# Attention whose two chunks of heads accumulate into one 128-row tile, written out with its steps laid over six turns

## The diff under test

The two chunks go into one tile of 128 rows. Each head still has a slot of 32 rows shared with one head of the other chunk: its values are put into columns 0 to 15 or 16 to 31 of zeros, and both products accumulate in PSUM. The denominators accumulate likewise, with a half of ones in place of `ones`. Reciprocal and multiply then take 128 columns in place of 256, and the output projection is one matmul in place of two. Its result goes to bank 6 in place of bank 4. GpSimd copies the values in four pieces a turn in place of one. The loop is written out (`unrolled`, shown above), with lags up to five in place of three. `qk` waits for an earlier `add` (`s.x1`), since both use bank 6.

```diff
-                sp.wait_ge(s.zero, 3)
+                sp.wait_ge(s.zero, 2)
...
-                for chunk in range(NC):
-                    for tile_at in range(HC):
+                for tile_at in range(HC):
+                    for chunk in range(NC):
                         h = HC * (tile_at % 2) + 2 * chunk + tile_at // 2
-                        sp.dma_start(WoP[HP * tile_at:HP * tile_at + HD, chunk, :],
-                                     a["L2_gnn_Wo_T"][h * HD:(h + 1) * HD, :]).then_inc(s.w, 16)
+                        at = HP * tile_at + HD * chunk
+                        sp.dma_start(WoP[at:at + HD, :], a["L2_gnn_Wo_T"][h * HD:(h + 1) * HD, :]).then_inc(s.w, 16)
...
-        s = sems("att", "zero qk_ps qk score top ex pT pTa vp pv inv ot y x1")
+        s = sems("att", "zero half0 half1 qk_ps qk score top ex pT pTa vp pv inv ot y x1")
         SW = HEADS * T
         EXS = EXP[:, 0:2 * SW].rearrange("p (a n) -> p a n", a=2)
         PTA = EXP[:, 2 * SW:4 * SW].rearrange("p (a n) -> p a n", a=2)
+        VP = EXP[:, 4 * SW:4 * SW + 2 * HEADS * HP].rearrange("p (a h d) -> p a h d", a=2, h=HEADS)
+        SUMS = EXP[:, 5120:5120 + 2 * HP].rearrange("p (k d) -> p k d", k=2)
         QKS = WA
-        OT, INV = WC, WD
-        VP = EXP[:, 4 * SW:4 * SW + 2 * HEADS * HP].rearrange("p (a h d) -> p a h d", a=2, h=HEADS)
+        OT = WC[:, :, 0:T]
+        INV = WD[:, :, 0:T]
+        NUM, DEN = PS[7][:, 0:T], PS[7][:, T:2 * T]
+        OUT = PS[6][:, 0:H]
         NEGMAX = lb("NEGMAX", [P, 2, HEADS])
         with nc.Block() as block:
             @block.gpsimd
             def _(pool):
                 pool.memset(VP, 0.0).then_inc(s.zero, 1)
+                pool.memset(SUMS, 0.0).then_inc(s.half0, 1)
+                pool.wait_ge(s.half0, 1)
+                for k in range(2):
+                    pool.memset(SUMS[:, k, HD * k:HD * (k + 1)], 1.0).then_inc(s.half1, 1)
                 pool.wait_ge(s.zero, 1)
 
                 def vp(i, par, half):
-
                     reused(pool, s.pv, i, 2)
-                    pool.tensor_copy(VP[:, par, :, 0:HD], cols(VAL, i, H).rearrange("p (h d) -> p h d", h=HEADS)
-                                     ).then_inc(s.vp, 1)
-                pipelined(pool, B, [(1, vp)])
+                    at = VP[:, par].rearrange("p (c k m) d -> p c k m d", c=2, k=2)
+                    val = cols(VAL, i, H).rearrange("p (c k m d) -> p c k m d", c=2, k=2, m=2)
+                    for k in range(2):
+                        for c in range(2):
+                            pool.tensor_copy(at[:, c, k, :, HD * k:HD * (k + 1)], val[:, c, k]).then_inc(s.vp, 1)
+                unrolled(B, [(3, vp)])
 
             @block.tensor
             def _(pe):
                 def qk(i, par, half):
                     reused(pe, s.qk, i, 1)
+                    if i >= 5:
+                        pe.wait_ge(s.x1, i - 4)
                     for at, wt in enumerate((WqP, WkP)):
                         for c in range(NC):
                             last = pe.matmul(tile(PS[6], at * NC + c), wt[:, c * HC:(c + 1) * HC, :].rearrange("p h d -> p (h d)"),
@@ -982,11 +993,11 @@
                     last.then_inc(s.qk_ps, 1)
 
                 def scores(i, par, half):
-
                     pe.wait_ge(s.qk, i + 1)
-                    reused(pe, s.ex, i, 1, 2)
                     for j in range(HC):
                         rows = slice(HP * j, HP * (j + 1))
+                        if i >= 1 and j % 2 == 0:
+                            pe.wait_ge(s.ex, 2 * (i - 1) + j // 2 + 1)
                         for c in range(NC):
                             last = pe.matmul(tile(PS[j], c), QKS[rows, par, c * T:(c + 1) * T],
                                              QKS[rows, par, (NC + c) * T:(NC + c + 1) * T], start=True, stop=True)
@@ -995,41 +1006,34 @@
 
                 def transpose(i, par, half):
                     for k in range(2):
-                        if not isinstance(i, int) or i >= 1:
-                            pe.wait_ge(s.pTa, 2 * i)
-                            if not isinstance(i, int) or i >= 2:
-                                pe.wait_ge(s.x1, i - 1)
+                        if i >= 1:
+                            pe.wait_ge(s.pTa, 2 * (i - 1) + k + 1)
                         pe.wait_ge(s.ex, 2 * i + k + 1)
                         for n in range(4):
                             last = pe.transpose(tile(PS[4 + k], n), tile(EXS[:, par], 4 * k + n), ident[:])
                         last.then_inc(s.pT, 1)
 
                 def product(i, par, half):
-
-                    pe.wait_ge(s.vp, i + 1)
+                    if i == 0:
+                        pe.wait_ge(s.half1, 2)
+                    pe.wait_ge(s.vp, 4 * (i + 1))
+                    pe.wait_ge(s.pTa, 2 * i + 2)
                     reused(pe, s.ot, i, 1)
-                    for k in range(NC):
-                        pe.wait_ge(s.pTa, 2 * i + k + 1)
-                        for what in range(2):
+                    for dst, what in ((NUM, 0), (DEN, 1)):
+                        for k in range(2):
                             for n in range(HC):
                                 h = HC * (n % 2) + 2 * k + n // 2
-                                lhsT = ones[:, 0:HP] if what else VP[:, par, h, :]
-                                at = (2 * what + k) * T
-                                last = pe.matmul(PS[7][HP * n:HP * (n + 1), at:at + T], lhsT,
-                                                 tile(PTA[:, par], 4 * k + n), start=True, stop=True)
+                                last = pe.matmul(dst[HP * n:HP * (n + 1), :], SUMS[:, k, :] if what else VP[:, par, h, :],
+                                                 tile(PTA[:, par], 4 * k + n), start=(k == 0), stop=(k == 1),
+                                                 skip_group_check=True)
                     last.then_inc(s.pv, 1)
 
                 def output(i, par, half):
                     pe.wait_ge(s.ot, i + 1)
-
-                    pe.wait_ge(s.pTa, min(2 * i + 3, 2 * B) if isinstance(i, int) else 2 * i + 3)
-                    if isinstance(i, int) and i == B - 1:
-                        pe.wait_ge(s.x1, i)
-                    for k in range(NC):
-                        last = pe.matmul(PS[4][:, 0:H], OT[:, par, k * T:(k + 1) * T], WoP[:, k, :],
-                                         start=(k == 0), stop=(k == NC - 1))
-                    last.then_inc(s.y, 1)
-                pipelined(pe, B, [(1, scores), (2, transpose), (0, qk), (2, product), (3, output)])
+                    pe.wait_ge(s.qk, min(i + 5, B))
+                    reused(pe, s.x1, i, 1)
+                    pe.matmul(OUT, OT[:, par], WoP[:], start=True, stop=True).then_inc(s.y, 1)
+                unrolled(B, [(2, scores), (3, transpose), (5, output), (4, product), (0, qk)])
 
             @block.scalar
             def _(act):
@@ -1047,12 +1051,12 @@
                             last = act.activation(tile(EXS[:, par], 4 * k + n), tile(PS[j], c), ACT.Exp,
                                                   bias=NEGMAX[:, par, 4 * k + n:4 * k + n + 1])
                         last.then_inc(s.ex, 1)
-                pipelined(act, B, [(1, exps), (0, qk)])
+
+                unrolled(B, [(2, exps), (0, qk)])
 
             @block.vector
             def _(v):
                 def tops(i, par, half):
-
                     reused(v, s.ex, i, 2, 2)
                     for k in range(2):
                         v.wait_ge(s.score, 2 * i + k + 1)
@@ -1071,15 +1075,15 @@
 
                 def divide(i, par, half):
                     v.wait_ge(s.pv, i + 1)
-                    v.reciprocal(INV[:, par, 0:NC * T], PS[7][:, NC * T:2 * NC * T]).then_inc(s.inv, 1)
+                    v.reciprocal(INV[:, par], DEN).then_inc(s.inv, 1)
                     v.wait_ge(s.inv, i + 1)
                     reused(v, s.y, i, 2)
-                    v.tensor_tensor(OT[:, par, 0:NC * T], PS[7][:, 0:NC * T], INV[:, par, 0:NC * T], ALU.mult).then_inc(s.ot, 1)
+                    v.tensor_tensor(OT[:, par], NUM, INV[:, par], ALU.mult).then_inc(s.ot, 1)
 
                 def add(i, par, half):
                     v.wait_ge(s.y, i + 1)
-                    v.tensor_tensor(cols(X, i, H), cols(X, i, H), PS[4][:, 0:H], ALU.add).then_inc(s.x1, 1)
-                pipelined(v, B, [(1, tops), (2, weigh), (2, divide), (3, add)])
+                    v.tensor_tensor(cols(X, i, H), cols(X, i, H), OUT, ALU.add).then_inc(s.x1, 1)
+                unrolled(B, [(2, tops), (3, weigh), (5, add), (4, divide)])
 
 
         layer()
```

More of the change, by code:

```diff
@@ L870, in program @@
         WvT = lb("WvT", [P, H])
-        WoP = lb("WoP", [P, NC, H])
+        WoP = lb("WoP", [P, H])
         bo_b = lb("bo_b", [P, H])
@@ L892, in _ @@
                 pool.memset(WkP[:], 0.0).then_inc(s.zero, 1)
-                pool.memset(WoP[:], 0.0).then_inc(s.zero, 1)
                 def dev(i, par, half):
```

## The computation

```python
def _L2_gnn_ref(x, adj, Wq, Wk, Wv, Wo, bo):      # x already normalised; HEADS = 8, HEAD_DIM = 16
    q, k, v = (split_heads(x @ W.T) for W in (Wq, Wk, Wv))
    scores = jnp.einsum('bhqd,bhkd->bhqk', q, k) / math.sqrt(HEAD_DIM)
    scores = scores + jnp.log(adj + 1e-06)[:, None, :, :]
    attn = jax.nn.softmax(scores, axis=-1)
    out = jnp.einsum('bhqk,bhkd->bhqd', attn, v)
    out = out.transpose(0, 2, 1, 3).reshape(b, n, HIDDEN)
    return out @ Wo.T + bo
# x = x + _L2_gnn_ref(_layernorm(x), adj, ...)
```

## Where the time went without the edit

| what | value |
|---|---|
| time, median of 3 (lowest, highest) | 2184.33 us (2182.02, 2193.84) |
| the profiled execution: time, span | 2187.74 us, 2186.0 us |
| granted TensorE clock over the span | 0.871 of full speed |
| attention: first to last `tops` begins | 903.7 to 1262.4 us |
| busy in 960 to 1080 us: PE, DVE, ACT, POOL | 91.12, 101.59, 55.72, 6.22 us, clock 1.00 |
| `output` on PE (L1029) in one turn | 4 matmul records, 0.71 us |
| `divide`'s multiply on DVE (L1077), 128x256 | 0.42 us |
| the exponentials on ACT (L1047) in one turn | 8 instructions, 2.18 us |

### Profiler output for the unedited kernel

One profiled execution on the slowest core, in us unless ns is written; L12 is line 12 of the kernel. 1 busy time (PEld: TensorE's weight loads), 2 busy tenths in 40 slices (PEclk: granted clock), 3 DMA queues, 4 the chain that ended last, 5 costly groups with the idle time before them and its releaser, 6 DMA issues. The chain is left out here.

```text
span 2186.0 us, 44351 instructions
## 1 busy us (share of the span) xinstructions
PE 1681.4 (77%) x13042; PEld 1405.4 (64%) x13042; DVE 1264.0 (58%) x4542; ACT 847.9 (39%) x2667; POOL 782.5 (36%) x1118
## 2 busy tenths in 40 slices
PE   4657999987658966677777779944999967772996
PEld 3555777766548965566666657734999955661663
DVE  5663333349865756588888865423333348872453
ACT  2333444433336642344444434312666623330000
POOL 3440000003316655300000017773655633553565
PEclk9888999998879985699999989976999976775887
DMA  2200000001014420000000031111222242202331
GB/s 70 58 29 8 1 1 1 1 13 30 29 32 126 121 71 0 1 0 0 0 0 0 0 108 42 47 53 52 71 72 71 72 109 84 73 24 68 93 83 46
DMA packets 138231, 96.26 MB, mean 44 GB/s; under 512 B 25692, under 2 KB 128895, under 8 KB 138066
## 3 DMA queue, kind: packets, MB, share of 16 engines
q1 hardware_dynamic: 117586, 65.74, 11.3%
q0 software_dynamic: 13568, 25.90, 3.6%
q10 hardware_dynamic: 6912, 2.65, 0.5%
HBM read 62.95 MB, written 33.35 MB: 44 GB/s over the span
## 5 line engine op out<-in xcount | busy, mean ns | idle before, releaser
L1047 ACT ACTIVATE EXP<-BANKS,NEGMAX 128x128 f32<-128x128 f32 x512 | 139.3, 383 | 190.9 <-DVE NEGMAX L1059 190.9
L1361 POOL DMA_INDIRECT scratch_made<-FEAT x136 | 146.5, 1077 | 126.6 <-DVE FEAT L1490 123.8
L195 PE MATMUL BANKS<-ident,WA 128*128 128x128 f32 x256 | 62.5, 391 | 163.2 <-DVE WA L189 163.2
L1425 ACT ACTIVATE FEAT<-BANKS,EXP 128x128 f32<-128x128 f32 x544 | 155.5, 368 | 81.5 <-PE BANKS L1402 81.5
L195 PEld LDWEIGHTS BANKS<-ident,WA 128*128 128x128 f32 x256 | 42.4, 197 | 174.4 <-DVE WA L189 137.0
L412 PE MATMUL BANKS<-FEAT,ident 128*128 128x256 f32 x588 | 149.9, 383 | 0.0
L1402 PE MATMUL BANKS<-FEAT 128*128 128x128 f32 x1088 | 144.8, 276 | 0.0
L1411 PE MATMUL BANKS<-AUX,FEAT 128*128 x1088 | 143.9, 275 | 0.5 <-ACT FEAT L1425 0.4
L1074 DVE RECIPROCAL WD<-BANKS 128x256 f32<-128x256 f32 x64 | 112.5, 1758 | 54.5 <-PE BANKS L1018 54.5
L970 POOL COPY EXP<-AUX 128x128 f32 (+1 forms) x64 | 18.9, 296 | 340.7 <-PE BANKS L1018 340.6
L1164 POOL DMA_INDIRECT scratch_sent<-FEAT,POS x128 | 124.0, 969 | 40.6 <-issue 37.4
(11 more groups left out here) (362 smaller groups left out, 4604.5 us busy)
## 6 DMA issues: line engine op xcount, KB each, us to landing
EXP<-in_L_ffn_W SPq DMA_DIRECT2D x128, 128.0 KB, 2.1
FEAT<-scratch_sent SPq DMA_DIRECT2D x136, 64.5 KB
STAGE<-in_adj SPq DMA_DIRECT2D x32, 256.0 KB, 3.0
EXP<-scratch_made SPq DMA_DIRECT2D x32, 256.0 KB, 3.6
FEAT<-scratch_sent SPq DMA_DIRECT2D x96, 65.5 KB, 1.9
X<-in_x SPq DMA_DIRECT2D x16, 256.0 KB, 3.3
scratch_sent<-NONE SPq DMA_DIRECT2D x48, 65.5 KB, 3.4
scratch_sent<-FEAT,POS POOLq DMA_INDIRECT x192, 2.3
```

Of the source, the lines that this page charges most:

```text
L195: last = pe.transpose(tile(ps, k), tile(src, k), ident[:])
L1047: last = act.activation(tile(EXS[:, par], 4 * k + n), tile(PS[j], c), ACT.Exp, bias=NEGMAX[:, par, 4 * k + n:4 * k + n + 1])
L1361: pool.indirect_dma_start(out=made2, out_offset=bass.IndirectOffsetOnAxis(ap=XI_I[:, t % R_IN, H:ROW2], axis=0), in_=YO[:, t % R_OUT, :], ...
L1425: last = act.activation(tile(HR[:, t % R_H], c), tile(PS[2 + t % 2], c), ACT.Gelu, bias=BT[:, c, t:t + 1])
```

## On the chip

The kernel now needs 2.9% less time.

The changed kernel takes 2133.71 us (median of 4, 2119.94 to 2138.99) against 2189.09 us for the kernel before (median of 4, 2182.02 to 2202.67). The ratio is 0.9712, with a 95% interval of 0.9673 to 0.975: 2.9% faster. The profiled execution has a span of 2134.2 us against 2186.0, at a mean granted clock of 0.858 against 0.871.

A forecast was written before the change was run, and what follows sets the result against it. It took a new ring between VectorE and TensorE to set the attention turn, 4.7 us against 5.78: 1.05 us over 62 turns, 65 us. With 4 us for filling and draining, 2184 - 65 + 4 = 2123; predicted 2122 us, range 2102 to 2145.

The forecast's parts named there:

- The new ring: Attention turn after the change: scores, `tops`, `weigh`, `add`, `qk`, next scores, claimed at 4.7 us against 5.78 before.
- The pieces: Parts of the 4.7 us: scores seen 0.6, `tops` 2 x 0.68, `weigh` likewise less 0.15, `add` 0.28, TensorE 0.24, `qk` 1.05.
- The division: VectorE's reciprocal (1.76 us to about 0.9) and multiply (0.42 to about 0.28): 1.0 us off VectorE, and out of the ring.
- The turn before: Attention turn of the kernel before, transpose to transpose: 5.78 us, set by a ring between VectorE and TensorE.
- two more turns of filling and draining: Longer lags in the attention loop add two partly empty turns, at an estimated cost of 4 us.
- The rival, code fetched anew: Written-out attention code fetched every turn holds engines 1.3 us: turns 6.0 us, kernel 2200 us; chance of slower 0.03.
- everything after the attention stays as it was: Work after the attention phase: the sum 2184 - 65 + 4 gave it no term, so no change was assumed.
- The start of the sum: Time of the whole kernel before the change, from which the forecast subtracts: 2184 us.

## Looking back

### Why the prediction was right, and where its sizes were off

**The main cause.** The gain is a shorter wait between VectorE and TensorE in each of the 64 attention turns. Before, each turn closed a ring of transposes, qk, products, division, `add` and transposes again, 5.69 us in the mean of four, with TensorE idle for 1.3 to 1.4 us. After, the division is outside the ring, which runs through scores, `tops`, `weigh`, `add` and `qk` in 4.73 us. The attention went from 375.0 to 312.3 us.

**The new ring: right, in place and in size.** The prediction named it as scores, `tops`, `weigh`, `add`, `qk` and gave 4.7 us; the trace has 4.73, with `qk` waiting 0.66 us for `add`. The proof is the run with `add` moved ahead of `weigh` on VectorE: the wait vanished, the turn fell to 4.02 us and the kernel to 2090.4 us. The pieces were less exact: from scores to `tops` went 0.85 us where 0.6 was assumed, `tops` with `weigh` took 2.39 where 2.57 was, and from `add` to `qk` went 0.43 where 0.52 was. That they cancelled to a hundredth is luck. The wait exists because `qk` and the output projection share a PSUM bank: `qk` fills its 512 columns, and the output goes into the first 128 of them. The Trainium skill, "PSUM — Partial Sum Buffer", section "PSUM bank collisions raise a hardware error", states that two engines must be kept apart by bank and quadrant, not by address, so other columns of a bank in use would not have freed `qk`. No run here shows a collision.

**The division.** The prediction listed as gains both the halved division (1.0 us off VectorE; 0.94 measured) and the division leaving the ring. Only one can be cashed, as its sum did by taking the new ring. With the new order and lags, written out, but the two chunks left apart and so the division at full length, a turn was 4.73 us as with the full change, and the attention 59.3 us shorter than before. With the chunks accumulated and the division halved, but the old loop and order, the attention was 55.0 us shorter, since that cuts the old ring to 4.83 us. Both together gave 62.7. On top of the new order the halving is worth 3.4 us of attention, outside the steady turns, and no gain of it shows in the kernel's time: 2126.09 us without it, 2133.71 with it. With the long division VectorE was busy for 119.14 of 120 us at turns of 4.73, so the turns of 4.02 that came with `add` moved should need the short one; no run tried them without it.

**The turn before was oversized, and the phase came near by two errors that cancelled.** The prediction took 5.78 us from one turn; the turns of the loop alternate between 5.60 and 5.78, 5.69 in the mean. Against 4.73 that is 0.96 us a turn, 60 us over 62 turns, where the prediction had 65. For two more turns of filling and draining it charged 4 us. The attention as a whole saved 62.7 us, so they cost nothing, and about 3 us more came from outside the steady turns. The forecast for the phase, 65 - 4 = 61 us, was near for that reason.

**The rival, code fetched anew, did not come.** Written out and otherwise unchanged, the attention took 368.1 us instead of 375.0: the loop's form had cost 0.11 us a turn, though no branch of TensorE or VectorE lies in the longer of its two turns. The packets of the larger instruction queue rose from 76 to 106 in the changed kernel and in the one with `add` moved, where TensorE was busy for 120 of 120 us: no stall.

**The step that missed: everything after the attention stays as it was.** The forecast of 2122 us took that for granted, and the kernel measured 2133.7. In the profiled executions the work after the attention took 922.5 us instead of 911.3. Its last stretch has the same instruction counts and took 419.5 us at a mean granted clock of 0.67, against 408.7 at 0.71. The six profiled kernels fall into two groups: the three with the long division took 407 to 409 us there, the three with the halved one 419 to 420. Even so this is not shown to be the change's doing. With the halved division in the old loop, the profiled execution was the longest of five, 2140.22 us at a mean clock of 0.859; the other four took 2126.45 to 2134.21 us at 0.865 to 0.868. Time and clock differ together from execution to execution without the halving too: the kernel before gave 2186.66 us at 0.869 and 2218.32 at 0.849, and the changed kernel 2119.94 us at 0.868 and 2138.99 at 0.857. The lowest times of both, 2182.02 and 2119.94, are 62.1 us apart, about what the attention saved. The start of the sum was a low draw as well: it was 2184.33 us, the median of three executions, where thirteen others of the kernel before had a median of 2197.74; the change is 64.0 us below that. What sets the clock's pattern in that stretch stays open.

### What to carry to other kernels

Find the ring before pricing the parts: add start-to-start times around the loop of waits until they give the turn, and count what an edit takes out of that ring only. Two edits that each open the same ring don't add up, here 59.3 and 55.0 us alone and 62.7 together. Read the turn over several turns, since a loop's turns can differ. After each edit look for the next ring; it may be opened by swapping two steps in one engine's list, which was worth 42.6 us more of the attention here.

### What the runs showed of the hardware

- The reciprocal costs 6.3 ns for each column more ((1758 - 948) / 128), the multiply of the same shapes 1.0 ns ((424 - 291) / 128). At 128 columns it is still the longest single VectorE instruction of the turn.
- VectorE did a turn whose listed lengths add up to 5.02 us in 4.73 us (new order, division at full length), since consecutive instructions overlap in the records. A limit added up from durations is too high.
- The loop's form cost time, and not by its branches: two turns of the loop took 5.60 + 5.78 = 11.38 us, two written out 2 x 5.57 = 11.14, so 0.24 us for each pass. The longer turn holds no branch of TensorE or VectorE; the shorter holds one of each, 208 ns on TensorE's queue and 56 ns on VectorE's. The Trainium skill, "Advanced Engine Details and Errata", section "Control Flow Timing", gives about 108 ns for a compare-and-branch; the trace has about twice that on TensorE and half on VectorE.
- The mean granted clock of one and the same stretch differed between 0.67 and 0.73 from kernel to kernel, with 12 us between them, and the times of one kernel followed its mean clock.
